# Moving the first fold sum to GpSimd, grouping the LoRA products by three and joining the 22 projections

## The chip, the cores and the metric

The kernel runs on all 8 NeuronCores of one Trainium2 chip, each core on 4 of the 32 samples. The metric is the time of one execution on the device, in microseconds, of the slowest core. Lower is better.

## What is computed

`x` is (32, 64, 1024). Two blocks follow each other, each with a residual:

```python
# block 1
c   = grouped_conv(x, L0_cond_weight, K=9) + cond @ c_weight.T + bias
def qlora(x, wq, A, B):                      # wq is repeated 4 times along its columns
    return x @ tile(wq, (1, 4)).T + (x @ A.T @ B.T) * 0.5
x   = x + qlora(silu(qlora(c, w1q, a1, b1)) * qlora(c, w3q, a3, b3), w2q, a2, b2)
# block 2
att = softmax(MLP(cond))                     # 8 experts of a 64 x 64 channel mix
y   = (att @ weights) @ x + att @ bias_k
x   = x + (y * sum_of_top8(softmax(y @ router_weight.T)) + top8_weights @ expert_bias)
```

The hidden width is 2752. Since `wq` is repeated four times, the input of a qlora layer can be summed over its four quarters ("folds") before the product: for the second layer these are four quarters of the 2752 hidden values.

## The kernel before

Each core has its 256 tokens (4 samples by 64 channels) as columns. The hidden rows of block 1 are cut into 22 units of 128: units 0 and 1 hold the remainder, and units 2 + 4s to 5 + 4s are the four folds of slot s, for five slots. Iteration i (of UP = 11) makes units 2i and 2i + 1: each unit is a gate and an up value, both 128x256, side by side in one PSUM bank. `unit()` gives the bank: eight banks serve four iterations, so iteration i + 4 reuses those of iteration i.

Every product is made exact enough by splitting operands in a high part (rounded by ScalarE) and a low part (subtracted by VectorE). So for iteration i, ScalarE makes `wH` (`split_w`, L423), VectorE `wL` (L571), and TensorE does `layer(i, q, True)` for four quarters: 6 products of 128x256 each (L888, L889, L894), 24 in all. The LoRA term of a unit is a product with only 12 rows of the array (`lora`, L876); four positions of 32 rows exist, and a unit takes the position e + 2 (i mod 2), e being its place in the iteration. LoRA products of the iterations from 4 on open the bank, and stand in sets of two iterations ahead of iterations 4, 6, 8 and 10; a set waits on h_ok until the hidden values of the iterations that held its banks are made.

When unit at is done, ScalarE applies Silu (`gates`, L445) and VectorE multiplies gate and up value (`hidden`, L583: one operand from SBUF, one from PSUM), counted in h_ok. Once all four folds of a slot are there, VectorE sums them (`fold_h`: L589 two pairs at once, 128x512, to foldsum; L591 their sum, to hf), ScalarE rounds the sum (`round_h`, L465) and VectorE subtracts (`split_h`, L595, hsL). All engines run their instructions in program order; the order of the work around the change is written out by hand in four loops over i, one per engine.

Behind iteration 10 TensorE makes the LoRA projections of the second layer (`z2_units`, L931: one product, recorded as two, for each of 22 units, 32 columns of the array), then the second layer (`second`, L943 to L945: three products of 128x512 for each slot and half d), whose weights are split in the same way (`round_w2` L450; `split_w2` L648, the last, masked one L651). `router_sums` is a small product, `second_ends` (L951, L953) the remainder and the LoRA term, which needs the z2 sums (L1116) of z2s (L757, L759), which VectorE makes behind all of split_w2. `second` waits for hsL_ok and for `w2L_ok` slot by slot.

GpSimd copies a2T (L368) and sel (L388), waits for four w2L and mixes the expert weights (`mixing`, L376 to L385), for block 2. SyncE starts the transfers; those of the weights end near 52 us. Unchanged parts: the first conv and its turning, the router and the output.

Of the kernel before, what the change touches and what calls it, by code (L numbers as in the profile page):

```python
# [8 lines left out]
ALU = mybir.AluOpType  # L9
# [15 lines left out]
FOLD = 4  # L25
# [9 lines left out]
ND = L // BANK  # L35
HID = 2752
J = HID // FOLD
FULL = J // P
REM = J - FULL * P
UNITS = 2 + FULL * FOLD  # L40
UP = UNITS // 2
AHEAD = 4
LB = (UP + 1) // 2 * 2
FIRST_LB, REST_LB = slice(0, AHEAD), slice(AHEAD, LB)
RANK = 2
LR = 2 * RANK
# [37 lines left out]
def build(nc, packA, packB, packC, ident_d, conv_d, pick_d, xg_d, xT_d, xn_d, ash_d, w_d, b_d, a2_d, w2_d, eb_d, out):  # L84
    with ExitStack() as ctx:
# [61 lines left out]
        hr = sb("hr", [P, UNITS, TOK])  # L147
        foldsum = sb("foldsum", [P, 2, TOK])
# [32 lines left out]
        def sem(name):  # L181
# [29 lines left out]
        wH_half, wH_ok, wL_half, wL_ok, w_done, unit_ps, gate_ok, h_ok, pair_ok, fold_ok = (  # L211
            sem(n) for n in ("wH_half", "wH_ok", "wL_half", "wL_ok", "w_done", "unit_ps", "gate_ok", "h_ok", "pair_ok", "fold_ok"))
# [21 lines left out]
        def C(name, rows=slice(0, P)):  # L234
            return pc[rows, FC[name]]
# [119 lines left out]
        @block.gpsimd  # L355
        def _(pool):
            pool.memset(warm[:], 0.0).then_inc(warm_ok, 1)  # L357
            pool.wait_ge(in_b, 16)
            pool.tensor_copy(wide[:].rearrange("d (g r c) -> d g r c", g=GROUPS, r=RES),
                             B("cwT").rearrange("d (g r c) -> d g r c", g=GROUPS, r=1).to_broadcast([P, GROUPS, RES, GCH])).then_inc(wide_ok, 1)  # L360
            pool.memset(y2[:, :, :, :, TAPS - 1:], 0.0).then_inc(pad_ok, 1)
            pool.memset(braw[:], 0.0).then_inc(zero_lora, 1)
            pool.memset(agg[:], 0.0).then_inc(zero_agg, 1)
            pool.memset(remB[:].bitcast(F32), 0.0).then_inc(zero_rem, 1)

            pool.wait_ge(in_a2, 16)
            times = QD // RANK
            pool.tensor_copy(a2T[:].rearrange("p u (t r) -> p u t r", t=times),  # L368
                             a2n[:].rearrange("p u (t r) -> p u t r", t=1).to_broadcast([P, UNITS, times, RANK])).then_inc(a2_ok, 1)

            def mixing(p):

                by = attB[:, p, :].rearrange("p (k o) -> p k o", o=1).to_broadcast([P, KEXP, CH + 1])
                if p:
                    pool.wait_ge(agg_ok, 3 * p)
                pool.tensor_tensor(mixed[:], mix_w, by, ALU.mult).then_inc(mixed_ok, 1)  # L376
                pool.wait_ge(mixed_ok, 3 * p + 1)
                pool.tensor_tensor(mixed[:, 0:4], mixed[:, 0:4], mixed[:, 4:8], ALU.add).then_inc(mixed_ok, 1)
                pool.wait_ge(mixed_ok, 3 * p + 2)
                pool.tensor_tensor(mixed[:, 0:2], mixed[:, 0:2], mixed[:, 2:4], ALU.add).then_inc(mixed_ok, 1)  # L380
                pool.wait_ge(mixed_ok, 3 * p + 3)
                for s in halves:
                    pool.tensor_tensor(agg[s, p, s], mixed[s, 0, 0:CH], mixed[s, 1, 0:CH], ALU.add).then_inc(agg_ok, 1)
                pool.wait_ge(agg_ok, 3 * p + 2)
                pool.tensor_tensor(agb[:, p:p + 1], mixed[:, 0, CH:], mixed[:, 1, CH:], ALU.add).then_inc(agg_ok, 1)  # L385

            pool.wait_ge(in_c, 16)
            pool.tensor_copy(sel[:], C("sel").rearrange("p (t k) -> p t k", t=1).to_broadcast([P, NQD, QD])).then_inc(sel_ok, 1)  # L388
            pool.wait_ge(attB_ok, 1)
            pool.wait_ge(zero_agg, 1)  # L390
            pool.wait_ge(w2L_ok, 4)
            for p in range(PAIRS):
                mixing(p)
# [3 lines left out]
        def _(act):  # L397
# [65 lines left out]
            def round_h(s):  # L463
                act.wait_ge(fold_ok, s + 1)
                act.activation(hsH[:, s], hf[:, s], ACT.Copy).then_inc(hsH_ok, 1)  # L465
# [59 lines left out]
            for i in range(UP):  # L525
                gates(i)
                if i >= 1 and i + WRING < UP:
                    split_w(i + WRING)
                if i in (1, 2):
                    remainder(i - 1)  # L530
                if 4 <= i < UP:
                    round_w2(i - 4)
                if i >= 3 and i % 2 == 1:
                    round_h((i - 3) // 2)
            spark_of(3, ACT.Exp)
            round_h(FULL - 1)
            act.wait_ge(in_eb, 16)
# [19 lines left out]
        def _(dve):  # L557
# [26 lines left out]

            def fold_h(s):

                at = 2 + s * FOLD
                dve.wait_ge(h_ok, at + FOLD)
                dve.tensor_tensor(foldsum[:], hr[:, at:at + 2], hr[:, at + 2:at + FOLD], ALU.add).then_inc(pair_ok, 1)  # L589
                dve.wait_ge(pair_ok, s + 1)  # L590
                dve.tensor_tensor(hf[:, s], foldsum[:, 0], foldsum[:, 1], ALU.add).then_inc(fold_ok, 1)  # L591

            def split_h(s):
                dve.wait_ge(hsH_ok, s + 1)
                dve.tensor_tensor(hsL[:, s], hf[:, s], hsH[:, s].bitcast(F32), ALU.subtract).then_inc(hsL_ok, 1)  # L595
# [49 lines left out]
            def split_w2(s):  # L645
                dve.wait_ge(w2H_ok, s + 1 if s < FULL else FULL + 2)
                if s < FULL:
                    dve.tensor_tensor(w2L[:, s], w2raw[:, s], w2H[:, s].bitcast(F32), ALU.subtract).then_inc(w2L_ok, 1)  # L648
                else:

                    dve.scalar_tensor_tensor(w2L[:, FULL + 1], w2t[:].bitcast(F32), A("wtail"), w2raw[:, FULL + 1],  # L651
                                             ALU.mult, ALU.add).then_inc(w2L_ok, 1)
# [74 lines left out]
            for i in range(UP):  # L727
                hidden(i)
                if i >= 1 and i + WRING < UP:
                    split_w(i + WRING)  # L730
                if i == 0:
                    dve.wait_ge(h_ok, 2)
                    dve.tensor_tensor(remsum[:], hr[:, 0], hr[:, 1], ALU.add).then_inc(rem_sum, 1)
                if i == 1:
                    dve.wait_ge(rem_swap, 2)
                    dve.tensor_tensor(remsum[:], remsum[:], remswap[:], ALU.add).then_inc(rem_all, 1)
                if i == 3:
                    dve.wait_ge(rem_hi, 1)
                    dve.scalar_tensor_tensor(remA[:], remhi[:].bitcast(F32), A("rem"), remsum[:], ALU.mult, ALU.add)\
                        .then_inc(rem_ok, 1)  # L740
                if i == 5:
                    dve.wait_ge(in_c, 16)
                    dve.tensor_reduce(sumrwP[:], rwT.rearrange("p t e -> p e t"), AX.X, ALU.add).then_inc(sumrwP_ok, 1)
                if i >= 2 and i % 2 == 0:
                    fold_h((i - 2) // 2)
                if i >= 4 and i % 2 == 0:
                    split_h((i - 4) // 2)
                if i == UP - 2:
                    split_w2(0)
                    split_w2(1)  # L750
            split_w2(2)
            split_h(FULL - 1)
            split_w2(3)
            split_w2(4)
            split_w2(FULL)
            dve.wait_ge(z2_ps, 1)
# [37 lines left out]
        def _(pe):  # L794
# [132 lines left out]
            def z2_units(units):  # L927
                for at in units:
                    q = at % NQD
                    pe.wait_ge(h_ok, at + 1)  # L930
                    ins = pe.matmul(ps[q * QD:(q + 1) * QD, 6, 0:TOK], a2T[:, at, :], hr[:, at], start=(at < NQD),  # L931
                                    stop=(at >= UNITS - NQD), skip_group_check=True)
                return ins
# [152 lines left out]
                layer(3, q, True)  # L1086
            pe.wait_ge(BT_ok, 2)
            for i in range(AHEAD, UP):
                if i % 2 == 0:
                    both = range(i, min(i + 2, UP))  # L1090
                    pe.wait_ge(h_ok, 2 * (both.stop - AHEAD))
                    for m in range(2):
                        for ahead in both:
                            for e in range(2):
                                lora(ahead, m, e, False)
                pe.wait_ge(wL_ok, i + 1)
                for q in range(NQD):
                    layer(i, q, True)
            pe.wait_ge(a2_ok, 1)
            pe.wait_ge(h_ok, UNITS - 2)  # L1100
            z2_units(range(UNITS - 2))
            for s in range(FULL - 1):
                for d in range(ND):
                    second(0, d, range(s, s + 1))
            z2_units(range(UNITS - 2, UNITS)).then_inc(z2_ps, 1)
            router_sums()
            for d in range(ND):
                second(0, d, range(FULL - 1, FULL))
            pe.wait_ge(rem_ok, 2)
            wait_w2(pe, FULL)  # L1110
            for d in range(ND):
# [177 lines left out]
```

## Time and profile before

| | us |
|---|---|
| median of 3 runs | 92.39 (91.91 to 92.46) |
| the profiled execution | 92.36 |
| its span, slowest core (7) | 90.6 |
| spans of the 8 cores | 89.6 to 90.6 |
| granted TensorE clock, 8 cores | 0.980 to 0.997 |

The profile is of one execution, on the slowest core. In a timeline a row has the start in us from the span's start, the duration in us, the engine, the line of the kernel, the operation, the tiles out<-in, the shapes and the count of instructions merged in the row; in brackets the idle time of the engine before it and what ended it. Durations of neighbouring matmuls overlap, as they are pipelined; the distance of their starts is what one costs. PE is TensorE, DVE VectorE, ACT ScalarE, POOL GpSimd.

### The profile page before, as it was taken

The page shows a single profiled execution, that of the slowest core. Times are in us where ns is not written, and L with a number is a line of the kernel's source. Part 1 is how long each engine was busy: PE and PEld are TensorE (multiplying, and loading weights), DVE is VectorE, ACT ScalarE, POOL GpSimd, SP SyncE. Part 2 cuts the span into 40 slices and gives each one's busy share as a digit, 9 for nine tenths or more (in the row PEclk, how much of TensorE's full clock was granted, in tenths as well). Part 3 has the DMA queues.
Part 4 walks back from the last instruction along what each step waited for, and adds up shares of the span by engine and source line. Part 5 has one row for each costly group of instructions (what it writes and reads, how often), then busy time and mean ns, then how long its engine had stood idle before and what let it go on. Part 6 is the DMA issues. An engine that isn't in the chain of part 4 may idle for free.

```text
span 90.6 us, 1904 instructions; the slowest of 8 cores (89.6 to 90.6 us)
## 1 busy us (share of the span) xinstructions
PE 83.3 (92%) x754; PEld 72.6 (80%) x754; DVE 61.8 (68%) x130; ACT 47.6 (53%) x97; POOL 12.5 (14%) x24
## 2 busy tenths in 40 slices
PE   5999799896999999999999999999999999999530
PEld 5997689792898989999899895785878899889320
DVE  0036365715896889999999999997298202882890
ACT  4150157906794999999898549800000536213700
POOL 1073000000030100000000000069894000000000
PEclk9999999999999999999999999999999999999998
DMA  1988999999999999999999700000000000005006
GB/s 19 310 140 192 308 290 271 171 284 387 356 299 286 341 302 326 351 344 331 344 329 313 279 27 0 0 0 0 7 0 0 0 0 0 0 7 203 29 15 216
DMA packets 6160, 16.02 MB, mean 177 GB/s; under 512 B 852, under 2 KB 2264, under 8 KB 6152
## 3 DMA queue, kind: packets, MB, share of 16 engines
q1 hardware_dynamic: 6008, 15.68, 56.6%
q10 hardware_dynamic: 144, 0.23, 0.7%
q8 instruction: 6, 0.10, 0.4%
q14 instruction: 2, 0.02, 0.1%
HBM read 14.86 MB, written 1.05 MB: 176 GB/s over the span
## 4 chain that ended last, share of the span: by engine, by line
PE 70%; DMA 11%; SPq 11%; DVE 2%; issue 1%; DVEq 1%; ACT 1%
DMA xT<-xT 11%; PE ps L888 11%; PE ps L889 9%; PE ps L894 9%; PE ps L943 5%; PE ps L945 5%; PE ps L944 5%; PE ps L966 4%; PE ps L931 3%; SPq L317 3%; PE ps L876 3%; SPq L329 2%; PE ps L990 2%; SPq L325 2%; PE ps L1021 1%
## 5 line engine op out<-in xcount | busy, mean ns | idle before, releaser
L888 PE MATMUL ps<-xsH,wL 128*128 128x256 f32 x88 | 23.7, 293 | 0.3 <-DVE wL L571 0.3
L889 PE MATMUL ps<-xsH,wH 128*128 128x256 f32 x88 | 22.5, 278 | 0.0
L888 PEld LDWEIGHTS ps<-xsH,wL 128*128 128x128 f32 x88 | 16.5, 188 | 1.3 <-DVE wL L571 0.4
L894 PE MATMUL ps<-xsL,wH 128*128 128x256 f32 x88 | 17.3, 278 | 0.0
L889 PEld LDWEIGHTS ps<-xsH,wH 128*128 128x128 f32 x88 | 16.5, 188 | 0.0
L894 PEld LDWEIGHTS ps<-xsL,wH 128*128 128x128 f32 x88 | 13.4, 188 | 0.0
L571 DVE TENSOR_TENSOR wL<-wraw,wH 128x1024 fp32r<-128x1024 f32 x8 | 9.8, 1220 | 1.1 <-ACT wH L423 1.1
L470 ACT ACTIVATE flT<-ps 128x512 f32<-128x512 f32 (+1 forms) x5 | 2.5, 509 | 14.8 <-PE ps L966 14.7
L445 ACT ACTIVATE hr<-ps 128x256 f32<-128x256 f32 x22 | 7.6, 383 | 3.9 <-PE ps L894 2.9
L798 PE MATMUL ps<-warm 128*128 128x128 bf16 x100 | 8.1, 251 | 1.0 <-POOL warm L357 1.0
L423 ACT ACTIVATE wH<-wraw 128x1024 fp32r<-128x1024 f32 x8 | 8.5, 1064 | 0.6 <-DMA wraw<-w 0.6
L583 DVE TENSOR_TENSOR hr<-hr,ps 128x256 f32<-128x256 f32 x22 | 8.3, 414 | 0.6 <-ACT hr L445 0.6
L798 PEld LDWEIGHTS ps<-warm 128*128 128x128 bf16 x100 | 7.5, 117 | 1.2 <-POOL warm L357 1.0
L943 PE MATMUL ps<-w2H,hsH 128*128 128x512 f32 x20 | 8.3, 413 | 0.0
L945 PE MATMUL ps<-w2H,hsL 128*128 128x512 f32 x20 | 7.9, 395 | 0.0
L944 PE MATMUL ps<-w2L,hsH 128*128 128x512 f32 x20 | 7.9, 395 | 0.0
L376 POOL TENSOR_TENSOR mixed<-pc,attB 128x520 f32<-128x520 f32 x2 | 2.9, 1467 | 29.4 <-DVE w2L L648 29.3
L450 ACT ACTIVATE w2H<-w2raw 128x1024 fp32r<-128x1024 f32 x6 | 6.3, 1057 | 0.0
L648 DVE TENSOR_TENSOR w2L<-w2raw,w2H 128x1024 fp32r<-128x1024 f32 x5 | 5.9, 1218 | 0.0
L400 ACT ACT_TABLE_LOAD x4 | 5.1, 1283 | 1.2 <-PEq L1268 1.2
L605 DVE TENSOR_REDUCE sm<-ps 128x1 f32<-128x64 f32 x2 | 0.4, 224 | 6.4 <-PE ps L1007 5.1
L943 PEld LDWEIGHTS ps<-w2H,hsH 128*128 128x128 f32 x20 | 3.8, 188 | 1.1 <-issue 0.4
(163 smaller groups left out, 141.1 us busy)
## 6 DMA issues: line engine op xcount, KB each, us to landing
wraw<-w SPq DMA_DIRECT2D x10, 512.0 KB, 14.0
w2raw<-w SPq DMA_DIRECT2D x7, 512.0 KB, 19.1
xT<-xT SPq DMA_DIRECT2D x2, 512.0 KB, 10.6
x<-xn SPq DMA_DIRECT2D x2, 512.0 KB, 18.3
out<-fl SPq DMA_DIRECT2D x3, 256.0 KB, 2.6
pc<-packC SPq DMA_DIRECT2D x1, 596.0 KB, 14.3
xg<-xg SPq DMA_DIRECT2D x2, 264.0 KB, 5.2
xg<-xg SPq DMA_DIRECT2D x4, 132.0 KB, 5.9
```

Of the source, the lines that this page charges most:

```text
L423: act.activation(wH[:, i % WRING], wraw[:, i], ACT.Copy).then_inc(wH_ok, 1)
L445: act.activation(hr[:, 2 * i + e], unit(2 * i + e, 0), ACT.Silu).then_inc(gate_ok, 1)
L450: act.activation(to, w2raw[:, s], ACT.Copy).then_inc(w2H_ok, 1)
L571: dve.tensor_tensor(wL[:, i], wraw[:, i], wH[:, i % WRING].bitcast(F32), ALU.subtract).then_inc(wL_ok, 1)
L583: dve.tensor_tensor(hr[:, at], hr[:, at], unit(at, 1), ALU.mult).then_inc(h_ok, 1)
L798: pe.matmul(ps[:, bank, 0:P], warm[:], warm[:], start=True, stop=True)
L888: pe.matmul(to, lo, xsH[:, f], start=(f == 0 and m == 0 and not last), stop=False, skip_group_check=True)
L889: pe.matmul(to, hi, xsH[:, f], start=False, stop=False, skip_group_check=True)
L894: ins = pe.matmul(to, wH[:, i % WRING, at:at + P], xsL[:, f], start=False, stop=(last and f == FT - 1), skip_group_check=True)
L943: pe.matmul(to, hi, w2H[:, s, cols], start=(s == 0), stop=False)
L944: pe.matmul(to, hi, w2L[:, s, cols], start=False, stop=False)
L945: pe.matmul(to, lo, w2H[:, s, cols], start=False, stop=False)
```

## The change

Four edits that belong together.

- The first sum of a slot's folds (128x512 to foldsum) goes from VectorE to GpSimd, as `pair_h(s)` for all five slots, in GpSimd's order behind the copy of sel and ahead of `mixing`. It waits for the hidden values, and from the second on for the second sum of the slot before, as foldsum is one buffer. VectorE's `fold_h` keeps the second sum and waits for pair_ok.
- `fold_h`, `split_h` and ScalarE's `round_h` each stand one iteration later. Behind the loop VectorE's order changes so that the third and fourth w2L stand on both sides of the last `fold_h`.
- The LoRA sets from iteration 4 on hold iterations 4 and 5, 6 to 8, and 9 and 10, where they held two, two, two and one.
- TensorE first does the second products of slots 0 and 1, then all 22 projections in one piece, then slots 2 to 4; before it did 20 projections, slots 0 to 3, two projections and slot 4.

```diff
+LORA_SETS = {4: range(4, 6), 6: range(6, 9), 9: range(9, UP)}
...
+            def pair_h(s):
+
+                at = 2 + s * FOLD
+                pool.wait_ge(h_ok, at + FOLD)
+                if s:
+                    pool.wait_ge(fold_ok, s)
+                pool.tensor_tensor(foldsum[:], hr[:, at:at + 2], hr[:, at + 2:at + FOLD], ALU.add).then_inc(pair_ok, 1)
+
...
             pool.tensor_copy(sel[:], C("sel").rearrange("p (t k) -> p t k", t=1).to_broadcast([P, NQD, QD])).then_inc(sel_ok, 1)
+            for s in range(FULL):
+                pair_h(s)
...
-                if i >= 3 and i % 2 == 1:
-                    round_h((i - 3) // 2)
+                if i >= 4 and i % 2 == 0:
+                    round_h((i - 4) // 2)
...
             def fold_h(s):
 
-                at = 2 + s * FOLD
-                dve.wait_ge(h_ok, at + FOLD)
-                dve.tensor_tensor(foldsum[:], hr[:, at:at + 2], hr[:, at + 2:at + FOLD], ALU.add).then_inc(pair_ok, 1)
                 dve.wait_ge(pair_ok, s + 1)
                 dve.tensor_tensor(hf[:, s], foldsum[:, 0], foldsum[:, 1], ALU.add).then_inc(fold_ok, 1)
...
-                if i >= 2 and i % 2 == 0:
-                    fold_h((i - 2) // 2)
-                if i >= 4 and i % 2 == 0:
-                    split_h((i - 4) // 2)
+                if i >= 3 and i % 2 == 1:
+                    fold_h((i - 3) // 2)
+                if i >= 5 and i % 2 == 1:
+                    split_h((i - 5) // 2)
                 if i == UP - 2:
                     split_w2(0)
                     split_w2(1)
+            split_h(FULL - 2)
             split_w2(2)
+            fold_h(FULL - 1)
+            split_w2(3)
             split_h(FULL - 1)
-            split_w2(3)
             split_w2(4)
             split_w2(FULL)
...
-                if i % 2 == 0:
-                    both = range(i, min(i + 2, UP))
-                    pe.wait_ge(h_ok, 2 * (both.stop - AHEAD))
+                if i in LORA_SETS:
+                    pe.wait_ge(h_ok, 2 * (LORA_SETS[i].stop - AHEAD))
                     for m in range(2):
-                        for ahead in both:
+                        for ahead in LORA_SETS[i]:
                             for e in range(2):
                                 lora(ahead, m, e, False)
...
-            pe.wait_ge(h_ok, UNITS - 2)
-            z2_units(range(UNITS - 2))
-            for s in range(FULL - 1):
+            pe.wait_ge(h_ok, UNITS - 4)
+            for s in range(2):
                 for d in range(ND):
                     second(0, d, range(s, s + 1))
-            z2_units(range(UNITS - 2, UNITS)).then_inc(z2_ps, 1)
+            z2_units(range(UNITS)).then_inc(z2_ps, 1)
             router_sums()
-            for d in range(ND):
-                second(0, d, range(FULL - 1, FULL))
+            for s in range(2, FULL):
+                for d in range(ND):
+                    second(0, d, range(s, s + 1))
```

## Rows read from the trace of the kernel before

**Rows 1.** The page: busy time by engine, and the chain that ended last.

```profile
PE 83.3 (92%) x754; PEld 72.6 (80%) x754; DVE 61.8 (68%) x130; ACT 47.6 (53%) x97; POOL 12.5 (14%) x24
...
PE 70%; DMA 11%; SPq 11%; DVE 2%; issue 1%; DVEq 1%; ACT 1%
```

**Rows 2.** Timeline of TensorE (start, us, engine, line) around three LoRA sets.

```profile
28.77 0.75 PE L876 MATMUL ps<-zT,BT 12*128 12x256 f32 x16
...
38.24 0.39 PE L894 MATMUL ps<-xsL,wH 128*128 128x256 f32 x2
38.56 0.51 PE L876 MATMUL ps<-zT,BT 12*128 12x256 f32 x8
...
39.23 0.28 PE L889 MATMUL ps<-xsH,wH 128*128 128x256 f32 x1
...
50.94 0.50 PE L876 MATMUL ps<-zT,BT 12*128 12x256 f32 x4
```

**Rows 3.** Timeline of VectorE, iterations 2 to 4.

```profile
32.98 0.74 DVE L583 TENSOR_TENSOR hr<-hr,ps 128x256 f32<-128x256 f32 x2
34.00 1.23 DVE L571 TENSOR_TENSOR wL<-wraw,wH 128x1024 fp32r<-128x1024 f32 x1 [0.27 <-ACT wH L423]
35.15 0.69 DVE L589 TENSOR_TENSOR foldsum<-hr 128x512 f32<-128x512 f32 x1
35.87 0.42 DVE L591 TENSOR_TENSOR hf<-foldsum 128x256 f32<-128x256 f32 x1
...
36.87 1.22 DVE L571 TENSOR_TENSOR wL<-wraw,wH 128x1024 fp32r<-128x1024 f32 x1
...
38.40 0.75 DVE L583 TENSOR_TENSOR hr<-hr,ps 128x256 f32<-128x256 f32 x2
```

**Rows 4.** Timeline of ScalarE: wH of iteration 6, the last gate of iteration 9.

```profile
35.00 1.06 ACT L423 ACTIVATE wH<-wraw 128x1024 fp32r<-128x1024 f32 x1
...
51.04 0.38 ACT L445 ACTIVATE hr<-ps 128x256 f32<-128x256 f32 x1 [0.98 <-PE ps L894]
```

**Rows 5.** Timeline of TensorE: end of layer 9, the projections, the z2 sums.

```profile
50.62 0.39 PE L894 MATMUL ps<-xsL,wH 128*128 128x256 f32 x2
...
54.39 2.37 PE L931 MATMUL ps<-hr,a2T 128*32 128x256 f32 x40
...
62.48 0.63 PE L931 MATMUL ps<-hr,a2T 128*32 128x256 f32 x4
...
65.23 0.28 PE L1116 MATMUL ps<-z2s,sel 128*128 128x256 f32 x1
```

**Rows 6.** Chain that ended last, in order of time: start us, us, what.

```profile
57.19 0.23 PE ps L944
```

**Rows 7.** Timeline of GpSimd: mixing, both samples' first two steps.

```profile
59.64 1.87 POOL L376 TENSOR_TENSOR mixed<-pc,attB 128x520 f32<-128x520 f32 x1 [29.32 <-DVE w2L L648]
61.59 1.59 POOL L378 TENSOR_TENSOR mixed<-mixed 128x260 f32<-128x260 f32 x1
...
64.76 1.06 POOL L376 TENSOR_TENSOR mixed<-pc,attB 128x520 f32<-128x520 f32 x1
65.90 0.74 POOL L378 TENSOR_TENSOR mixed<-mixed 128x260 f32<-128x260 f32 x1
```

**Rows 8.** Timeline of VectorE: masked 128x1024 operations, and the weights beside mixing.

```profile
22.08 1.28 DVE L666 SCALAR_TENSOR_TENSOR BT<-bH,pa,braw 128x1024 fp32r<-128x1024 f32 x1 [0.19 <-ACT bH L436]
...
58.24 2.35 DVE L648 TENSOR_TENSOR w2L<-w2raw,w2H 128x1024 fp32r<-128x1024 f32 x2
60.51 2.08 DVE L651 SCALAR_TENSOR_TENSOR w2L<-w2t,pa,w2raw 128x1024 fp32r<-128x1024 f32 x1
```

**Rows 9.** Instructions of line 376: duration ns min/median/max, first and last start us.

```profile
L376 POOLq MODIFY_POOL_CONFIG  x2: 11/11/11, 30.3 to 30.3; - x2
```

**Rows 10.** DMA view from 31 to 32 us, then 37.5 to 38.3: packets, MB, share.

```profile
q14 instruction: 1, 0.01, 7.7%
...
q14 instruction: 1, 0.01, 2.8%
```

## The prediction

> **What bounds the kernel now.** I read the page first. TensorE is busy 92% of the span, VectorE 68%, GpSimd 14%, and 70% of the chain that ended last is TensorE's own [rows 1]: time leaves when TensorE gets less to do, and comes when it has to wait. Then TensorE's timeline. From 28.8 to 62.5 us it runs without a wait on data that I can see, and a set of LoRA products stands between two layers: the layer before it has its last two products from 38.24 on, the set starts at 38.56, and the next layer's second product stands at 39.23. A product of 128x512 takes 0.23 us of the chain [rows 6], one of 128x256 half of it, 0.117; so these two leave room at 38.47, and the second product without a set would stand at 38.59: a set of 8 costs 0.64 us. The set of 4 lasts 0.50 against 0.51 for 8, so it costs the same, and the 16 at 28.77 last 0.75 [rows 2].
>
> VectorE's timeline shows an engine without slack of its own in these iterations: from 34.00 on each operation starts when the one before ends [rows 3]. It is not the bound, since it finishes weights ahead: wL of iteration 6, made from 36.87 on, is wanted at 38.6. ScalarE's row for wH of iteration 6 says when VectorE may start it: 35.00 + 1.06 = 36.06 [rows 4].
>
> **LoRA sets.** Before, sets stand ahead of iterations 4, 6, 8 and 10, after, ahead of 4, 6 and 9. In a set of three, iterations 6 and 8 use the same rows of the array, so its products fall into four rounds as those of the 16 do: 0.75 − 0.51 = 0.24 us over a set of 8, so 0.88 [rows 2]. The sum goes from 4 × 0.64 = 2.56 to 0.64 + 0.88 + 0.64 = 2.16: −0.40 us. Up to the end of layer 9 it is +0.24 (0.88 + 0.64 against 0.64 + 0.64), behind it −0.64.
>
> **Projections in one piece.** The 40 products of the first 20 units take 2.37 us, 0.06 each; the last 4, alone, take 0.63 [rows 5]. Joined to the row they cost 4 × 0.06 = 0.24: −0.39 us. The last two units are ready in time: second products of two slots (12 × 0.23 = 2.8 us) now stand in front.
>
> **What set three waits for.** The product for iteration 8 goes to iteration 4's banks, so the set at iteration 6 needs the hidden values of iteration 4, where before it needed those of iteration 3. VectorE has them at 38.40 + 0.75 = 39.15 now, TensorE is there at 38.47 [rows 2, 3]. So this edit leans on VectorE getting at least 0.7 us faster ahead of that place. Taking away the first sum there gives 0.72 (35.15 to 35.87); the second only moves behind remA, still ahead of hidden(4).
>
> **The first sum on GpSimd: its price.** No row has a 128x512 sum there. Undisturbed rows are 1.06 for 128x520 with a repeated operand, 0.74 for 128x260 with two full ones [rows 7]. Bounds: 1.06 from the first, 2 × 0.74 = 1.48 from the second; I take 1.3. VectorE paid 0.72.
>
> **Two engines that shut each other out.** The same rows show it. The 128x520 product takes 1.87 when it starts at 59.64, while VectorE is in a weight subtraction that ends near 60.6, and 1.06 when VectorE is idle. VectorE's 128x1024 operation from 60.51 then takes 2.08, where the same form took 1.28 alone, and GpSimd's next takes 1.59 instead of 0.74 [rows 7, 8]. Each time the later one starts its work when the other ends. All of these read two tiles in SBUF. hidden() reads one operand from PSUM, and I take it to be untouched. So a first sum costs VectorE up to 1.3 us of waiting where it was to save 0.72. For pair 0 the sum can start at 33.72, ahead of split_w(5) at 34.00, which then starts at 35.05: −0.72 + 1.05 = +0.33, hidden(4) ends at 39.5 and TensorE waits 39.5 − 38.47 = 1.0 us even if GpSimd is ready. Without exclusion: 39.15 − 0.72 = 38.43, no wait.
>
> **GpSimd isn't ready.** The first two-input operation of GpSimd is preceded by two MODIFY_POOL_CONFIG instructions at 30.3, right behind the copy to sel, while that operation itself stands at 59.64 [rows 7, 9]. Behind them queue 14 fetches instructions: a packet between 31 and 32, the next between 37.5 and 38.3 [rows 10]; the other cores have the same pair 6 to 7 us apart. I read it as the loading of the code for the operation (the profile doesn't say so). Before, 29 us of idleness hide it; now the first user is wanted at 33.72, and the cover is gone. Bounds for "ready": the end of the first packet (no delay), and 59.6, when the code surely runs. The nearest row is the second packet: I take 38.3. Then pair 0 ends at 38.3 + 1.3 = 39.6. VectorE, in order, has reached hf(0) by 37.7 (hidden(3) at 35.15, split_w(6) from 36.1 to 37.2, then remA) and stands; hidden(4) and split_w(7) are queued behind. hf(0) takes 0.35, hidden(4) 0.75: 40.7, and with 0.1 for semaphores 40.8. TensorE waits 40.8 − 38.47 = 2.3 us. ScalarE stands in the same time at round_h(0), with gates(5) behind it, but gets free at 40.4, before VectorE asks for them. What is late next: wL(7) ends at 42.0, wanted at 40.8 + 0.8 + 2.8 = 44.4; nothing.
>
> **Behind the loop.** Take T for the end of layer 9, 50.85 before [rows 5]. TensorE alone would reach the z2 sums (65.23 before, T + 14.4) at T + 14.4 − 0.64 − 0.39 = T + 13.4. VectorE: the gate of layer 9 comes at T + 0.2 [rows 4], hidden(9) ends at T + 1.0, hf(3), hsL(2), then w2L(0) at T + 2.9 and w2L(1) at T + 4.0 (1.14 each), hidden(10) at T + 4.7. TensorE wants w2L(0) at T + 2.8: 0.1 lost. Then pair 4 on GpSimd (1.3) shuts out w2L(2), and GpSimd's mixing, free once w2L(3) is there at T + 9.1, shuts out w2L(4) for 1.0 and the masked w2L for 0.7, where before it delayed only the latter. In total: 4.7 + 0.35 + 1.3 + 1.14 + 0.35 + 1.14 + 0.35 + 1.0 + 1.14 + 0.7 + 1.2 = T + 13.4, and z2s 0.9 later, T + 14.3. So TensorE is at the z2 sums at T + 14.4, where it was: the 1.03 us behind T are given back. Without exclusion z2s is there by T + 11.3 and they are kept.
>
> **The sum** against the profiled execution's own time, 92.36 us (span 90.6 and 1.8 around it; the median of the runs is 92.39, the same): +0.24 + 2.3 − 1.03 + 1.0 = +2.5, so 94.9 us.
>
> **Rivals.** (1) The code is there sooner, and only the exclusion costs: +0.24 + 1.0 − 1.03 + 1.0 = +1.2, 93.6 us. For it: the second packet need not be what the sum waits for. Against: it comes on every core at the same distance. Its upper part: if the code is ready while VectorE is in split_w(6) (36.1 to 37.2), pair 0 runs from 37.2, and 1.3 + 0.35 + 0.75 + 0.1 = 2.5 later, at 39.7, the set can start: a wait of 1.2 us, 93.8 us. The Trainium skill (GPSIMD Engine Reference, Instruction dispatch) says that the first call after a load pays about 6 us, which from 30.3 would be 36.3 and would end in this place; the traces so far bear it out as a delay of this size and no closer. (2) The second packet only begins the other instruction's load, as long as the first (6.7 us): ready at 45.0, 6.7 later, wait 9.0, 101.6 us; TensorE's idleness would then also cost clock, which stayed full over every wait of before. (3) The other side: VectorE and GpSimd pass each other in the loop, where hidden() lies between, and the code is ready by 33.7. Place: pair 0. It decides from the point where hidden(4) ends before 38.5; then there is no wait, and the gain behind T is kept: +0.24 − 1.03 = −0.8, 91.6 us. For it: five sums leave a full VectorE. Against: every meeting of the two in the rows is paid in full.
>
> **Chances.** Forecast 0.45; (1) 0.25; (2) 0.13; (3) 0.17. The measurement can tell about 1% from no change. From 93.0 to 98.0 us lie the forecast, (1) and a load that ends up to 3 us later; outside it (3) and the far part of (2). The forecast's own range is 94.0 to 96.0. Faster by over 1% (under 91.4) takes 0.07 of (3); within 1% (to 93.3) the rest of (3) and 0.08 of (1), 0.18; slower 0.75.
>
> **What would show it.** In the profile after: the configuration instructions still near 30; the first pair sum starting near 38.3 (right), near 33.7 (rival 1 or 3) or near 45 (2); a wait of the set at iteration 6 on hidden(4), 2.3 us; pair sums or weight subtractions of 2 us and more where the two engines meet (lengths of 1.3 and 1.22 everywhere would refute the exclusion); 44 projection products in a row of about 2.6 us; a wait of the z2 sums or of the fifth slot on VectorE. The forecast falls if GpSimd's load is over before 36, or if it can't be ready before 44.

## The result and the profile after

The changed kernel takes 92.91 us (median) against 92.19 us before: a ratio of 1.0075, with a 95% interval from 1.0047 to 1.0103. It is 0.7 us slower. One of its six executions took 100.88 us, with four cores at a granted clock of 0.82 to 0.87, and is left out of the ratio. The forecast was 94.9 us. Slower was right, the size was not: of the rivals, the first (the code is there, only the exclusion costs, 93.6 us) came closest; it too was 0.7 us too high, and its wait came at another layer. The profiled execution took 92.62 us.

The page of the changed kernel: busy time by engine, the chain by engine, and three groups (line engine op, tiles, shapes, count | busy us, mean ns of one | idle time before them and its end).

```profile
PE 83.1 (92%) x754; PEld 72.6 (80%) x754; DVE 61.5 (68%) x125; ACT 47.7 (53%) x97; POOL 21.2 (23%) x29
...
PE 59%; DMA 12%; SPq 10%; DVE 8%; ACT 5%; issue 3%; DVEq 1%
...
L378 POOL TENSOR_TENSOR foldsum<-hr 128x512 f32<-128x512 f32 x5 | 8.6, 1717 | 19.9 <-DVE hr L594 19.9
L582 DVE TENSOR_TENSOR wL<-wraw,wH 128x1024 fp32r<-128x1024 f32 x8 | 11.1, 1393 | 0.9 <-ACT wH L434 0.8
...
L656 DVE TENSOR_TENSOR w2L<-w2raw,w2H 128x1024 fp32r<-128x1024 f32 x5 | 7.9, 1606 | 0.0
```

TensorE's share of the chain fell from 70% [rows 1] to 59%; VectorE, 2% before, holds 8%. Five operations fewer on VectorE, and it is busy for the same time: its subtractions of weights have become longer, 1393 and 1606 ns on the average, where those of [rows 3] had 1.22 us. The next two views show which of them. GpSimd's timeline, then VectorE's (start us, us, engine, line, operation):

```profile
29.16 0.29 POOL L397 CAST sel<-pc 128x128 fp32r<-128x128 f32 x1 [4.05 <-DMA pc<-packC]
33.33 1.29 POOL L378 TENSOR_TENSOR foldsum<-hr 128x512 f32<-128x512 f32 x1 [3.87 <-DVE hr L594]
38.97 2.22 POOL L378 TENSOR_TENSOR foldsum<-hr 128x512 f32<-128x512 f32 x1 [4.36 <-DVE hr L594]
44.69 2.22 POOL L378 TENSOR_TENSOR foldsum<-hr 128x512 f32<-128x512 f32 x1 [3.50 <-DVE hr L594]
49.58 1.30 POOL L378 TENSOR_TENSOR foldsum<-hr 128x512 f32<-128x512 f32 x1 [2.67 <-DVE hr L594]
56.38 1.55 POOL L378 TENSOR_TENSOR foldsum<-hr 128x512 f32<-128x512 f32 x1 [5.50 <-DVE hr L594]
60.65 1.08 POOL L385 TENSOR_TENSOR mixed<-pc,attB 128x520 f32<-128x520 f32 x1 [2.72 <-DVE w2L L656]
```

```profile
33.53 2.17 DVE L582 TENSOR_TENSOR wL<-wraw,wH 128x1024 fp32r<-128x1024 f32 x1 [0.28 <-ACT wH L434]
...
38.82 1.21 DVE L582 TENSOR_TENSOR wL<-wraw,wH 128x1024 fp32r<-128x1024 f32 x1
39.95 0.74 DVE L594 TENSOR_TENSOR hr<-hr,ps 128x256 f32<-128x256 f32 x2
40.62 1.66 DVE L582 TENSOR_TENSOR wL<-wraw,wH 128x1024 fp32r<-128x1024 f32 x1
...
56.70 2.31 DVE L656 TENSOR_TENSOR w2L<-w2raw,w2H 128x1024 fp32r<-128x1024 f32 x1
...
60.74 2.08 DVE L656 TENSOR_TENSOR w2L<-w2raw,w2H 128x1024 fp32r<-128x1024 f32 x1
62.74 1.76 DVE L659 SCALAR_TENSOR_TENSOR w2L<-w2t,pa,w2raw 128x1024 fp32r<-128x1024 f32 x1
```

Read them side by side. A first sum that comes first or alone lasts 1.29 us. Pair 0 runs from 33.33 to 34.62, and the subtraction that VectorE starts at 33.53 lasts 2.17, 0.95 longer than usual: it works only from 34.6 on. Pair 1 starts inside the subtraction of 38.82, which keeps its 1.21; now GpSimd is the later one and takes 2.22. It then runs on beside hidden(), which reads PSUM and keeps its 0.74, and holds up the next subtraction, 1.66. Pair 3 falls in VectorE's idle time, 1.30. So who comes second waits, and hidden() is left alone.

TensorE's timeline has the two places in the loop where it pays, and the joined projections (x44; the row includes their last product's own length).

```profile
35.76 0.39 PE L898 MATMUL ps<-xsH,wL 128*128 128x256 f32 x1 [0.23 <-DVE wL L582]
...
38.45 0.40 PE L904 MATMUL ps<-xsL,wH 128*128 128x256 f32 x2
38.95 0.74 PE L886 MATMUL ps<-zT,BT 12*128 12x256 f32 x12
39.62 0.39 PE L898 MATMUL ps<-xsH,wL 128*128 128x256 f32 x1
...
57.62 2.78 PE L941 MATMUL ps<-hr,a2T 128*32 128x256 f32 x44
```

Layer 5 waits for wL(5): the subtraction from 33.53 ends at 35.70, and the layer starts at 35.76. The set of three lasts 0.74, as the 16 products of [rows 2] did, and stands 0.50 us behind the start of the layer's last two products, where before it was 0.32 [rows 2]: a wait of 0.2 us.

**Milestones.** Starts read off the timelines of all 8 cores, counted from the first LoRA product of the core, so that the different lengths of the opening drop out. "Layer 5" is that layer's second product. Median of the cores, us; the spread is below 0.05 except where two values stand.

| kernel | layer 5 | layer 6 | layer 10 | z2 sums | last product |
|---|---|---|---|---|---|
| before | 7.09 | 10.46 | 22.82 | 36.46 | 57.80 |
| after | 7.70 | 11.55 | 23.18 or 23.49 | 36.83 or 37.15 | 58.25 or 58.57 |

Half of the cores of the changed kernel have the lower values, half the upper; the last section tells what differs (three layers whose products stand further apart, 0.3 us in all). At the last product the loss is 0.45 on the former and 0.77 on the latter; the slowest core sets the time, and the timed runs say 0.7. It arises as +0.6 at layer 5 and +0.5 more at layer 6 (0.24 for the larger set, 0.1 to 0.2 of waiting in front of it, and 0.1 because layer 5's products stand 0.118 us apart where they stood 0.113 apart before); the set that is no longer there gives 0.4 to 0.7 back until layer 10; from there to the end the loss grows by 0.1, though the joined projections should have given 0.4.

### The profile page after: what moved, and what is told of

Its sections match the earlier page's. It is cut to its first block, busy times and chain, and to the rows that moved or that the text cites. A ratio compares the mean times of both kernels' runs of the same rounds, so it can differ in the third digit from the quotient of the medians.

```text
span 90.8 us, 1908 instructions; the slowest of 8 cores (89.3 to 90.8 us)
## 1 busy us (share of the span) xinstructions
PE 83.1 (92%) x754; PEld 72.6 (80%) x754; DVE 61.5 (68%) x125; ACT 47.7 (53%) x97; POOL 21.2 (23%) x29
## 4 chain that ended last, share of the span: by engine, by line
PE 59%; DMA 12%; SPq 10%; DVE 8%; ACT 5%; issue 3%; DVEq 1%
DMA xT<-xT 12%; PE ps L898 8%; PE ps L899 6%; PE ps L904 6%; PE ps L953 6%; PE ps L955 5%; PE ps L954 5%; PE ps L976 4%; DVE wL L582 4%; PE ps L941 3%; SPq L318 3%; SPq L330 3%; PE ps L886 2%; PE ps L1000 2%; ACT hr L456 2%
## 5 line engine op out<-in xcount | busy, mean ns | idle before, releaser
L378 POOL TENSOR_TENSOR foldsum<-hr 128x512 f32<-128x512 f32 x5 | 8.6, 1717 | 19.9 <-DVE hr L594 19.9
L582 DVE TENSOR_TENSOR wL<-wraw,wH 128x1024 fp32r<-128x1024 f32 x8 | 11.1, 1393 | 0.9 <-ACT wH L434 0.8
L656 DVE TENSOR_TENSOR w2L<-w2raw,w2H 128x1024 fp32r<-128x1024 f32 x5 | 7.9, 1606 | 0.0
L369 POOL COPY a2T<-a2n 128x704 f32<-128x704 f32 x1 | 0.8, 774 | 17.6 <-DMA a2n<-a 17.6
```

The costliest lines, as they stand in the source:

```text
L378: pool.tensor_tensor(foldsum[:], hr[:, at:at + 2], hr[:, at + 2:at + FOLD], ALU.add).then_inc(pair_ok, 1)
L582: dve.tensor_tensor(wL[:, i], wraw[:, i], wH[:, i % WRING].bitcast(F32), ALU.subtract).then_inc(wL_ok, 1)
```

## The experiments

Each was timed in 5 rounds against the kernel before; the kernel with the tiny sum has one execution. Ratios are to the kernel before. The milestones are medians of the cores. They stand together here and are used below. Single cores lie apart, by up to 0.4 us at the last product, in sets alone, sum and order, pair 0 later, earlier w2L(0) and best, because the distance of their layer products differs (last section).

| kernel | ratio (95%) | layer 5 | layer 6 | layer 10 | z2 sums | last product |
|---|---|---|---|---|---|---|
| order alone | 0.9970 (0.9938 to 1.0003) | 7.09 | 10.46 | 22.82 | 36.46 | 57.80 |
| sets alone | 1.0061 (1.0029 to 1.0093) | 7.09 or 7.20 | 11.32 | 23.27 | 36.90 | 58.24 |
| joined alone | 0.9962 (0.9933 to 0.9991) | 7.09 | 10.46 | 22.82 | 36.11 | 57.46 |
| sum and order | 1.0108 (1.0061 to 1.0156) | 7.70 | 11.16 | 23.52 | 37.16 | 58.51 |
| all but the sum | 1.0202 (1.0152 to 1.0251) | 7.09 | 11.61 | 23.56 | 37.82 | 59.18 |
| added sums | 1.0395 (1.0353 to 1.0436) | 7.71 | 11.17 | 24.04 | 40.12 | 61.46 |
| added fills | 1.0020 (0.9982 to 1.0057) | 7.17 | 10.60 | 23.13 | 36.74 | 58.11 |
| pair 0 later | 1.0061 (1.0026 to 1.0096) | 7.09 | 11.33 | 23.27 | 36.93 | 58.35 |
| earlier w2L(0) | 1.0027 (0.9994 to 1.0060) | 7.70 | 11.55 | 23.49 | 36.78 | 58.13 |
| best | 0.9897 (0.9861 to 0.9933) | 7.09 | 10.46 | 22.41 | 35.65 | 57.03 |
| 32 bytes higher | 1.0033 (1.0004 to 1.0062) | 7.17 | 10.60 | 23.13 | 36.74 | 58.10 |

### Is GpSimd ready? One tiny sum behind the copy to sel

```diff
             pool.tensor_copy(sel[:], ...).then_inc(sel_ok, 1)
+            pool.wait_ge(a2_ok, 1)
+            pool.tensor_tensor(tiny[:, 0:2], a2T[:, 0, 0:2], a2T[:, 0, 2:4], ALU.add)
```

> The kernel before, with one 128x2 sum on GpSimd right behind the copy to sel, its data long ready. Its start less that of the configuration instructions is the time of the code load. The prediction had 8 us, up to the second packet of queue 14; the changed kernel bounds it to 2.8 us and less on one core. Expected now: 1 to 2.8 us, with the second packet still 6 to 7 us behind the first.

GpSimd's timeline in that kernel (one execution, core 7). The two configuration instructions, not shown in it, start at 30.16 and 30.19.

```profile
29.91 0.29 POOL L389 CAST sel<-pc 128x128 fp32r<-128x128 f32 x1 [3.85 <-DMA pc<-packC]
30.25 0.19 POOL L391 TENSOR_TENSOR tiny<-a2T 128x2 f32<-128x2 f32 x1
```

The sum starts 0.06 us behind the second configuration instruction and lasts 0.19. On the other seven cores it is 0.06 too. There is no load to wait for at all, even less than the 1 us expected. The 128x512 sum doesn't wait for one either: in the changed kernel it starts at 33.33, and the hidden values that it needs are there at 33.2. Queue 14 still fetches two packets, 6 to 7 us apart; nothing of GpSimd waits for the second.

### The exclusion: added sums, and added fills of the same length

GpSimd gets work that nobody waits for and VectorE's work stays: once five sums that read two tiles, once two fills that read nothing.

```diff
+            for s in range(FULL):
+                at = 2 + s * FOLD
+                pool.wait_ge(h_ok, at + FOLD)
+                if s:
+                    pool.wait_ge(idle_ok, s)
+                pool.tensor_tensor(qsum[:, 0, :, 0:TOK], hr[:, at:at + 2], hr[:, at + 2:at + FOLD], ALU.add).then_inc(idle_ok, 1)
```

```diff
+            pool.wait_ge(a2_ok, 1)
+            pool.tensor_tensor(tiny[:, 0:2], a2T[:, 0, 0:2], a2T[:, 0, 2:4], ALU.add)
+            for s in range(FULL):
...
+                pool.memset(qsum[:], 0.0).then_inc(idle_ok, 1)
+                pool.memset(cs[:, 0], 0.0).then_inc(idle_ok, 1)
```

> The kernel before, in which GpSimd in addition makes the five first sums at the same places into a buffer nobody reads; VectorE's work is unchanged, nobody waits for GpSimd. Theory (exclusion when both engines read SBUF through two inputs): each added sum holds up the next subtraction of VectorE by up to 1.3 us, so wL(5) comes about 1 us later and layer 5 waits, and VectorE stays later from there on: +1 us or more, rows of 2 us and more for 1.22 us subtractions. Rival (no exclusion in the loop): 92.2, unchanged, all subtractions at 1.22.

> The same, with each added sum replaced by two fills of dead buffers that together last about as long (1.2 to 1.3 us) and read nothing, behind one tiny sum that brings the code in early. Theory: writing alone does not shut VectorE out, so the time stays at 92.2 and the subtractions at 1.22. Rival (any work of GpSimd slows VectorE): as slow as the run with the added sums.

VectorE beside the added sums (its timeline, core 0): a subtraction, a first sum and a second sum, each at a meeting.

```profile
33.89 2.20 DVE L578 TENSOR_TENSOR wL<-wraw,wH 128x1024 fp32r<-128x1024 f32 x1 [0.28 <-ACT wH L430]
...
41.06 1.80 DVE L596 TENSOR_TENSOR foldsum<-hr 128x512 f32<-128x512 f32 x1
...
48.88 1.42 DVE L598 TENSOR_TENSOR hf<-foldsum 128x256 f32<-128x256 f32 x1
```

GpSimd, then VectorE, beside the added fills (their timelines, core 7):

```profile
33.80 0.98 POOL L398 MEMSET qsum<- 128x1056 f32 x1 [3.52 <-DVE hr L594]
34.72 0.31 POOL L399 MEMSET cs<- 128x256 f32 x1
```

```profile
34.02 1.23 DVE L582 TENSOR_TENSOR wL<-wraw,wH 128x1024 fp32r<-128x1024 f32 x1 [0.28 <-ACT wH L434]
36.89 1.22 DVE L582 TENSOR_TENSOR wL<-wraw,wH 128x1024 fp32r<-128x1024 f32 x1
```

The fills run beside the first 1.0 us of the subtraction of 34.02, and it takes 1.23. Beside the sums the same subtraction takes 2.20. The sums cost 3.7 us at the last product, the fills 0.3; and these 0.3 aren't the fills', since the kernel with only the tiny sum has the same milestones to 0.01 us (7.17, 10.60, 23.13, 36.74, 58.11). So what shuts VectorE out is GpSimd reading SBUF while VectorE reads two tiles of it, not GpSimd at work. One tile read by GpSimd is enough: in the kernel before, its copy of a2T takes 0.77 us on most cores, and 1.22 on core 4, where a 128x512 subtraction of VectorE's (0.69 us) had started 0.10 us before it. On core 3 the copy starts 0.06 us ahead of the same subtraction and keeps its 0.77, and the subtraction takes 1.25. The Trainium skill (SBUF — State Buffer, Who interferes with whom) has it so: a VectorE instruction with two SBUF inputs contends with a GpSimd instruction that reads SBUF and not with one that only writes it, and the second to come is blocked until the first ends. The trace agrees: the subtraction of 33.53 in the changed kernel lost 0.95 us to a sum that had 1.09 left.

### The parts one by one

The order alone: both sums on VectorE, everything about them one iteration later, and the new order behind the loop. Then the same with the first sum on GpSimd.

```diff
-                if i >= 2 and i % 2 == 0:
-                    fold_h((i - 2) // 2)
+                if i >= 3 and i % 2 == 1:
+                    fold_h((i - 3) // 2)
...
+            split_h(FULL - 2)
             split_w2(2)
+            fold_h(FULL - 1)
+            split_w2(3)
             split_h(FULL - 1)
-            split_w2(3)
```

> The kernel before, with only the places moved: both sums on VectorE, but they, the rounding and the low part an iteration later, and VectorE's new order behind the loop. With the run that has the first sum on GpSimd in the same places it prices the move to GpSimd alone. Theory A (GpSimd's sum is a loss by itself, as it shuts VectorE out for longer than the 0.72 us it saves): this kernel is faster than that one, at 92.2. Theory B (in these places VectorE is so late that even a colliding GpSimd helps, since the run without GpSimd and with all other edits was slower than the changed kernel by 0.8 us): slower than that one or the same, above 92.9.

> The kernel before, with only the first sum on GpSimd, the second and its followers an iteration later, and VectorE's new order behind the loop; sets of two and split projections stay. Theory: layer 5 waits 0.5 us for wL(5), which VectorE can only make when GpSimd is done, and the z2 sums wait for a VectorE that is about 1 us later: +0.5 to +1.2 us, 92.7 to 93.4. Rival: not slower than before, since VectorE has 0.72 us less to do for each sum.

The order costs nothing: every milestone is that of the kernel before. The first sum on GpSimd costs 0.71 us at the last product, the ratios differ by 1.4%. Theory A holds: by itself GpSimd's sum is a loss. TensorE in that kernel, at layer 5:

```profile
35.66 0.39 PE L897 MATMUL ps<-xsH,wL 128*128 128x256 f32 x1 [0.33 <-DVE wL L581]
```

That one meeting, pair 0 with wL(5), is most of the 0.71: 0.61 stands at layer 5 already. The 0.1 that comes in layer 5 is no wait: its products stand 0.118 us apart where they stood 0.113 apart before, and on the one core that keeps 0.113, layer 6 is at 11.05. Behind layer 6 the loss only stays. VectorE is late behind the loop too, but nothing of TensorE's waits there with the old order of TensorE: the way from layer 10 to the z2 sums is 13.64 in both.

The LoRA sets alone, and the joined projections alone:

```diff
-                if i % 2 == 0:
-                    both = range(i, min(i + 2, UP))
-                    pe.wait_ge(h_ok, 2 * (both.stop - AHEAD))
+                if i in LORA_SETS:
+                    pe.wait_ge(h_ok, 2 * (LORA_SETS[i].stop - AHEAD))
```

```diff
+            for s in range(2):
+                for d in range(ND):
+                    second(0, d, range(s, s + 1))
+            z2_units(range(UNITS)).then_inc(z2_ps, 1)
```

> The kernel before, with only the LoRA sets changed to 4-5, 6-8 and 9-10. Theory (the two engines shutting each other out makes the change slow): the set at iteration 6 now waits for the hidden values of iteration 4, which VectorE has at 39.15 where TensorE is there at 38.47, so a wait of 0.7 us against 0.4 us saved: +0.3 us, about 92.5 us. Rival (the set of three itself is what costs): +0.7 us or more, as much as the whole change.

> The kernel before, with only the 22 projections joined behind slots 0 and 1. Theory: the change after saved about 0.1 us with it, up to 0.4 if VectorE's weights are on time, which in this kernel they are (fourth low weight 1.4 us ahead): 91.8 to 92.1 us. Rival (the order of TensorE behind the loop makes the change slow): slower than before by 0.3 us or more.

The sets alone are 0.44 us slower at the last product. TensorE's row of the set at iteration 6 names the reason, the hidden values of iteration 4, which this edit alone makes it wait for:

```profile
39.08 0.74 PE L877 MATMUL ps<-zT,BT 12*128 12x256 f32 x12 [0.36 <-DVE hr L584]
```

Not all of the 0.44 is waiting, though. Layers 8 and 9 have 0.118 us between products here, where the kernel before has 0.113, and that is 0.22 us; on cores 6 and 7 three layers have 0.113, and there the last product is at 57.92, only 0.12 behind.

The joined projections save 0.34 us, all of it between layer 10 and the z2 sums. So the three parts, +0.71, +0.44 and −0.34, add up to 0.81; the whole change has 0.45 or 0.77. The sum comes out once the layers' distances are taken out of each: for every layer, its length less its length in the kernel before, left out where a wait behind it hides it. What remains is the same on the eight cores of each of these four kernels, within 0.03 us: +0.60 for the sum, +0.22 for the sets, −0.35 for the projections, together +0.47, and +0.45 for the whole change. The cores at 0.77 have 0.32 us more, all of it in the distances of layers 5, 8 and 9. This is an account from the timelines; no run holds the distances fixed.

Everything but GpSimd, that is, the changed kernel with the first sum back on VectorE in front of the second:

```diff
-            for s in range(FULL):
-                pair_h(s)
...
             def fold_h(s):
 
+                at = 2 + s * FOLD
+                dve.wait_ge(h_ok, at + FOLD)
+                dve.tensor_tensor(foldsum[:], hr[:, at:at + 2], hr[:, at + 2:at + FOLD], ALU.add).then_inc(pair_ok, 1)
                 dve.wait_ge(pair_ok, s + 1)
```

> The changed kernel, with the first sum back on VectorE in front of the second; everything else as changed. Theory: no wait at layer 5, but hidden(4) stands behind both sums, at 39.15 as before, so the set of three waits 0.7 us; against 0.4 and 0.1 to 0.4 us saved: 92.0 to 92.4 us, 0.5 to 0.9 faster than the changed kernel. Rival: 92.9 or slower, as the sums are 0.72 us each more for a full VectorE.

I expected it to be faster than the changed kernel; it is slower, 1.0202. TensorE's two waits in it:

```profile
38.91 0.74 PE L879 MATMUL ps<-zT,BT 12*128 12x256 f32 x12 [0.86 <-DVE hr L584]
...
55.35 0.47 PE L946 MATMUL ps<-w2H,hsH 128*128 128x512 f32 x1 [0.73 <-DVE w2L L649]
```

The first I had foreseen at 0.7. The second I had not worked out: both sums of slot 3 now stand between hidden(9) and w2L(0), which TensorE, with the projections moved behind it, wants 2.4 us sooner than before. In this company the sum on GpSimd gives 0.6 to 0.9 us back (59.18 against 58.25 or 58.57), and 0.7 with the layers' distances taken out (+1.15 against +0.45). The same edit is a loss of 0.6 with the old sets and order of TensorE and a gain of 0.7 with the new: it depends on where VectorE's lateness is felt.

### Moving the meeting, and freeing the tail

Pair 0 held until wL(5) is made; and, as another edit of the changed kernel, the low part of the first second-layer weight one iteration sooner, in VectorE's idle time.

```diff
                 if s:
                     pool.wait_ge(fold_ok, s)
+                else:
+                    pool.wait_ge(wL_ok, 6)
```

```diff
+                if i == UP - 3:
+                    split_w2(0)
                 if i == UP - 2:
-                    split_w2(0)
                     split_w2(1)
```

> The changed kernel, with pair 0 on GpSimd held until wL of iteration 5 is there. Theory: the wait of layer 5 (0.5 us) goes, pair 0 runs beside hidden(3) and holds up wL(6) instead by about 0.6 us, hidden(4) comes at the same place or 0.2 us sooner than in the changed kernel, so the set of three waits 0.5 to 0.7 us instead of 0.2: about 0.0 to 0.2 us faster than the changed kernel, 92.7 to 92.9. Rival (the collision at pair 0 as a whole is the loss): 92.3.

> The changed kernel, with the low part of the first second-layer weight made one iteration sooner, in VectorE's idle time at iteration 8. Theory: what the joined projections save is lost behind the loop because VectorE is late: 0.25 us in front of slot 0, 0.1 at the z2 sums, 0.1 behind them; VectorE is 1.1 us earlier, so all of it comes back: 0.4 us under the changed kernel, 92.5 (0.3 over before). Rival: the tail is bound by the sum of pair 4 on GpSimd whatever stands before it: no change, 92.9.

With pair 0 later, layer 5 is on time again (7.09), and the set at iteration 6 pays instead: layer 6 at 11.33 against 11.55. The loss has mostly moved: with the layers' distances taken out it is +0.33 at the last product, where the changed kernel has +0.45. The timed runs can't show a gain as small as that: the ratio of 1.0061 can't be told from 1.0075. The earlier w2L(0) takes 0.4 us from the last product (58.13 against 58.57, 57.81 against 58.25 on the cores with the lower values) without touching the loop: it gave back what the joined projections had saved and VectorE's lateness had eaten. The timed ratios, 1.0027 and 1.0075, go the same way, but their intervals touch, so this rests on the milestones.

### A version faster than both

From the parts: the projections joined, the set of three where its hidden values are ready (sets 4 and 5, 6 and 7, 8 to 10), both sums on VectorE in their old places, and VectorE's router reduction moved from iteration 5 to 8.

```diff
+LORA_SETS = {4: range(4, 6), 6: range(6, 8), 8: range(8, UP)}
...
-                if i == 5:
+                if i == 8:
                     dve.wait_ge(in_c, 16)
```

> The kernel before, with the projections joined and LoRA sets 4-5, 6-7 and 8-10, the first sum on VectorE, and VectorE's router reduction moved from iteration 5 to 8 so that the set at iteration 8 finds the hidden values of iteration 6. Theory: TensorE is never made to wait by VectorE here, so both savings come through: 0.4 us for the joined projections and 0.4 for the set of three: 91.3 to 91.5. Rival: the set of three is no cheaper than two sets, or makes TensorE wait: 91.8 as with the joined projections alone.

It takes 91.49 us, a ratio of 0.9897 (0.9861 to 0.9933), 1% faster than before. The last product is at 57.03 against 57.80, as the two savings, 0.35 and 0.41, say. That the moved reduction is needed for it was not tried. TensorE's sets stand without a wait (rows of its timeline, core 7):

```profile
38.76 0.51 PE L877 MATMUL ps<-zT,BT 12*128 12x256 f32 x8
...
44.84 0.74 PE L877 MATMUL ps<-zT,BT 12*128 12x256 f32 x12
...
56.69 2.78 PE L932 MATMUL ps<-hr,a2T 128*32 128x256 f32 x44
```

## Why the prediction was right or wrong

- **Readiness of GpSimd: wrong, and the step that decided.** "I take 38.3": the second packet of queue 14 was read as the end of a load. The operation starts 0.06 us behind the configuration instruction. The 2.3 us wait built on it didn't come; that is 1.3 of the 2.0 us by which 94.9 was too high, as without it the sum has rival (1)'s 1.0. The Trainium skill (GPSIMD Engine Reference, Instruction dispatch) says that the first call to a freshly loaded kernel pays about 6 us; the first sum behind the configuration instructions does not pay it here: 0.06. Nothing in the rows tied the packet to readiness; the prediction said so and still gave this reading the largest chance.
- **Length of a first sum: right.** 1.3 taken, 1.29 measured.
- **Exclusion: right**, in both directions, hidden() untouched; shown by the kernels with added sums and added fills.
- **Its place: wrong by one layer.** For pair 0 it was predicted that wL(5) starts at 35.05 and that only hidden(4) and the set at iteration 6 feel it. "It finishes weights ahead" was read from iteration 6. wL(5) ended at 35.2 [rows 3], and the layer's second product stands at 28.77 + 7.09 = 35.86, its first 0.11 ahead: 0.5 us of slack, where wL(6) had 0.9 (38.1 against about 39.0). So the first wait is at layer 5, and most of the wait at the set is hidden behind it. Rival (1) priced 1.0 us at the set; measured are 0.6 at layer 5 and 0.2 at the set.
- **Set of three: right.** 0.74 for 12 products, as long as the 16 of four rounds; with its hidden values ready it saves what was said (22.41 against 22.82 at layer 10, 0.41 against 0.40).
- **Joined projections: right alone**, 0.34 to 0.35 against 0.39.
- **Given back behind the loop: right in kind, 0.6 too much.** Forecast were 1.0 us lost there, measured 0.4 (z2 sums 13.66 behind layer 10's second product after and 13.29 joined alone). The pieces: 1.1 instead of 1.3 at pair 4, and 0.9 and 0.5 instead of 1.0 and 0.7 at the two operations that meet mixing.
- **The sum.** With no load it is rival (1), 93.6 us, 1.2 above before; 0.7 came. Two of its terms were too large, what is lost in the loop by 0.3 and what is given back behind it by 0.5 to 0.6. Against them stand 0.3 us on half of the cores that are in no term, the distance of layer products; that the miss was not larger is in part luck. The range began at 93.0, 0.6 below that sum, and the 92.9 measured lies just outside. To a time within 1% of before, which is what came, the prediction gave 0.18.

## What to carry to other kernels

Before work is moved to GpSimd, look at which instructions of VectorE stand at its place and how many SBUF tiles each reads: a two-input sum of 1.3 us cost VectorE 0.95 us at a meeting with a subtraction and nothing beside a read of PSUM or a GpSimd fill. An engine that is full but ahead has a slack for each thing that it delivers, and the smallest of these, not that of the next iteration, says what a delay costs. And price an edit in the company it will have: the same sum was a loss of 0.6 us with one order of TensorE and a gain of 0.7 with another, while the joined projections and a set of three, put where its data were ready, gave 1% without it.

## What the runs showed of the hardware

**The distance of two layer products has three values.** At a granted clock of 1.00 (all eight cores of the changed kernel from 42.0 to 45.2 us) a layer product stands 0.113 or 0.118 us behind the one before, in some kernels 0.117, and the value holds for a whole layer or several. The same stretch on two cores of the changed kernel, core 0, then core 1: the last two products of one quarter of a layer and those of the quarter four later, 24 products on (timeline of TensorE):

```profile
42.23 0.39 PE L904 MATMUL ps<-xsL,wH 128*128 128x256 f32 x2
...
44.95 0.39 PE L904 MATMUL ps<-xsL,wH 128*128 128x256 f32 x2
```

```profile
42.31 0.40 PE L904 MATMUL ps<-xsL,wH 128*128 128x256 f32 x2
...
45.14 0.40 PE L904 MATMUL ps<-xsL,wH 128*128 128x256 f32 x2
```

24 products in 2.72 us on the one, 2.83 on the other. In the kernel before, layers 4, 5, 8 and 9 have 0.113 on all eight cores, the others 0.118; the value changes only where TensorE is interrupted, at a LoRA set or a wait. In the changed kernel layers 6 to 8 have 0.113 on cores 0, 3, 5 and 6 and 0.118 on the others: three times 0.11 us are the two values in the milestones. What sets it at an interruption stays open.

**Where buffers lie counts.** 32 unused bytes in each partition ahead of the later buffers:

```diff
         foldsum = sb("foldsum", [P, 2, TOK])
+        pad = sb("pad", [P, 8])
```

> The kernel before, with 32 unused bytes in each partition of SBUF in front of the summed hidden values, so that all later buffers lie 32 bytes higher. Theory (the distance of two layer products depends on where the buffers lie): four of the eight layers go from 0.113 to 0.117 us for each product, as in the two runs that had a small extra buffer there: +0.28 us, 92.5. Rival (it was the extra instruction on GpSimd): no change in any layer.

No layer has 0.113 on any core any more. On seven cores layers 4, 5, 8 and 9 go to 0.117, on core 2 layers 4 to 7 do and 8 and 9 go to 0.118; layer 10 goes from 0.118 to 0.117 on all. The last product moves from 57.80 to 58.10, and the ratio is 1.0033 (1.0004 to 1.0062). The tiny sum and the fills had the same extra bytes and the same milestones. So an experiment that adds a buffer should be compared with one that adds it and nothing else; a difference of 0.3% in this kernel can be an address.
